# Where one context projection and two scratch stores stand in the written order of a four-layer cross-attention kernel

## Chip, cores and metric

One core of one Trainium2 chip. The metric is the device time of one execution in microseconds, lower is better; the median of several runs is what is compared.

## The reference, cut to what matters

```python
def _attn(q_in, kv_in, resid, wq, bq, wk, bk, wv, bv, g, be, scale_by_seq, apply_triu):   # layer L2
    q = _heads(q_in @ wq + bq); k = _heads(kv_in @ wk + bk); v = _heads(kv_in @ wv + bv)   # 16 heads of 8
    qk = jnp.einsum('bhqd,bhkd->bhqk', q, k)
    if scale_by_seq:
        qk = qk / jnp.sqrt(jnp.asarray(qk.shape[-1], qk.dtype))
    a = jax.nn.softmax(qk, axis=-1)
    if apply_triu:
        a = a * jnp.triu(jnp.ones((s, s), a.dtype))
    z = _merge_buggy(jnp.einsum('bhqk,bhkd->bhqd', a, v))     # (b,h,s,dh) reshaped to (b,s,h*dh)
    return _ln(resid + z, g, be)
...
x = _L0_xattn_ref(x, ctx_1024, ...)        # self-attention, cross-attention, gated feed-forward
x = _L1_xattn_ref(x, ctx_1024, ...)        # cross-attention, then a scan over 256 tokens
x = _L2_xattn_ref(ctx_1024, x, ...)        # self-attention (triangle), cross-attention, feed-forward
x = _L3_xattn_ref(x, ctx_1024, mask, ...)  # Q from rmsnorm(x), K and V from rmsnorm(ctx), out @ Wo, rmsnorm
```

Two batches, 256 query tokens, 512 context tokens, width 128. The reshape without a transpose in L2 mixes heads and tokens; the kernel does it by a store to a scratch in HBM and a load back.

## The kernel before

There are six attention layers, named SA0, CA0, CA1, SA2, CA2, CA3, and each runs for batch 0 and batch 1. These twelve are the units 0 to 11: SA2.0 and SA2.1 are units 6 and 7, CA2.0 and CA2.1 are 8 and 9, CA3.0 and CA3.1 are 10 and 11. A unit is cut into groups of four heads, numbered through the kernel: unit 8 has groups 28 to 31, unit 9 has 32 to 35, unit 10 has 36 to 39 and unit 11 has 40 to 43. The scan between CA1 and SA2 takes from about 243 to 380 us.

For a group with 512 keys the work is:

- `scores`: eight tiles of 128 queries x 512 keys on PE (line 836), and for each the row maximum on DVE (`rowmax`, line 1259). After the eighth, DVE makes the shift (`shift_p`, lines 1267 and 1269), PE turns it and it goes into a row of the query pack, by a DMA of SP, or by ACT for the first group of a unit.
- `step`: one per 128 keys, so four. PE computes the transposed scores of the four heads with the shift in it (line 872), ACT takes the exponential (line 1092). Steps are numbered through the kernel: unit 8 has 80 to 95, unit 9 has 96 to 111, unit 10 has 112 to 127, unit 11 has 128 to 143. Step 88 is the first of group 30.
- `values`: one per step, probabilities times values on PE (line 909).
- `drain` (ACT copies the sums), `finish` (PE turns them, line 948; DVE divides, lines 1278 and 1281).

After its last group a unit of SA2 or CA2 goes through a chain: `zstore` (two stores by SP, line 791), `zload` (line 797), `zadd` (DVE, line 1299), stats, `pow` (POOL), norm, a transpose `nT`, in CA2 also `relu` and `ffout` and two more norms (b, c), and at last the query of the unit after the next: `qproj` (PE, line 988), `qsplit` (DVE, three bf16 parts) and `qload` (six writes by SP, line 732). So unit 6 makes the query of unit 8, unit 7 that of 9, unit 8 that of 10, unit 9 that of 11. The context of a CA unit is taken by `cnorm` (four scalings on POOL), `cT` (PE line 976, ACT), `kproj` (PE 988, two copies on ACT), `krest` and `ksplit` (POOL and ACT), `kload` (seven writes by SP, lines 771 and 777 for unit 11) and `vproj` (PE 999, ACT).

All results that PE hands to another engine from `scores`, `shift`, `finish`, projections and transposes go through a ring of three PSUM banks, in the order of the list below; a bank is free again when its reader is done.

The order is a single list, `SCHED`, from which every engine's program is written; each engine then executes its part strictly in that order, and SP does so with its DMA issues. `schedule()` makes the list: it repeatedly takes, among the items whose needs are met, the one with the lowest cost, which is the time at which PE (or its first engine) could begin it by the durations in `parts()`, plus a share of idle time, less a constant for its kind. Score tiles may run ahead up to `AHEAD = 3` groups of the one whose `finish` was last listed. Context items get the constant `EXTRA_FIRST = -0.45`, so they count as 0.45 later than they are. `needs()` says what has to stand in the list ahead of what; it also adds pairs that no data demands.

Of the kernel before, what the change touches and what calls it, by code (L numbers as in the profile page):

```python
# [101 lines left out]
GROUP_AT = {ug: gi for gi, ug in enumerate(GROUPS)}  # L102
STEPS = [(gi, kt) for gi, (u, _) in enumerate(GROUPS) for kt in range(KEYS[UNITS[u][0]] // 128)]
STEP_AT = {s: n for n, s in enumerate(STEPS)}
# [33 lines left out]
def last_step(u):  # L138

    return max(n for n, (gi, _) in enumerate(STEPS) if GROUPS[gi][0] == u) + 1  # L140
# [75 lines left out]
def needs():  # L216
# [3 lines left out]
    def line(items, *first):  # L220
        before = list(first)
        for item in items:
            n.setdefault(item, []).extend(before)
            before = [item]

    last_group = lambda u: GROUP_AT[(u, HEADS[UNITS[u][0]] // 4 - 1)]
    last_values = lambda u: ("values", last_step(u) - 1)
# [69 lines left out]
        line([("vproj", 2 * CA2 + b)], last_values(2 * CA0 + b))  # L297
        line([("vproj", 2 * CA3 + b)], ("flag",))
    line([("kload", 10)], ("maskprep",))
    line([("kload", 11)], ("maskprep",), last_values(7))  # L300
    contexts = [4, 5, 10, 11]
    line([("ctxstats",)], ("kproj", 1))
    for i, u in enumerate(contexts):
# [36 lines left out]
def schedule():  # L340

    need = needs()
    done, free, ring, uses, out = {}, {}, [0.0] * RING, 0, []
    extra = {k for k in need if k[0] in ("kproj", "krest", "ksplit", "kload", "vproj", "cnorm", "cT", "ctxstats", "mod1", "mod2", "maskprep", "flag")
# [1288 lines left out]
```

## Time and profile before

| | us |
|---|---|
| median of 3 runs | 631.65 |
| the runs | 629.17, 631.65, 707.47 |
| the profiled execution | 627.04 |
| its span in the profile | 625.2 |
| mean granted TensorE clock in it | 0.929 of full |

The profiled execution is one of its own. Times of places in the program are given in microseconds from the start of its span. Unit 8's first scores are at 461.3, its step 88 at 489.2, unit 9's last values end at 531.8, unit 10's first scores are at 541.1, unit 11's at 579.8.

### The profile page before, as it was taken

Reading aid. Unit: us, or ns where it says so; the run is one execution under the profiler, and the core shown is the slowest. Engines: PE = TensorE matmul, PEld = TensorE weight load, DVE = VectorE, ACT = ScalarE, POOL = GpSimd, SP = SyncE. Lnnn points to the kernel's source line nnn. Section 1 sums busy time; section 2 is a strip of 40 time slices with the busy share of each in tenths; the row PEclk is TensorE's granted clock in tenths of the full one; section 3 lists DMA queues with packets and bytes.
Section 4 is the critical chain, followed back from the end, with each engine's and each line's share of the span. In section 5 each row is a group of like instructions: output and inputs, shape, how many; then the busy total and the mean of one; then the engine's idle time right before and its main releaser. Section 6 shows DMA issues by size and latency. Waiting matters only on the chain.

```text
span 625.2 us, 10254 instructions
## 1 busy us (share of the span) xinstructions
PE 531.3 (85%) x3840; PEld 278.2 (44%) x3856; DVE 307.8 (49%) x810; ACT 266.2 (43%) x578; POOL 123.9 (20%) x123
## 2 busy tenths in 40 slices
PE   4899888999898777999999999759878899499884
PEld 3565543346355333555555556425424334144332
DVE  4746489966376522000000001736567894587772
ACT  1246546564634362333333331335605557046553
POOL 9314501011110108800000000125721001010000
PEclk9999999999968798999999997769969999679997
DMA  5711310000220200000000000320141010200000
GB/s 139 305 49 41 80 53 25 2 3 2 77 51 8 69 2 1 1 1 0 1 2 0 1 1 3 95 59 3 18 84 21 17 19 2 42 2 22 6 10 10
DMA packets 41482, 20.77 MB, mean 33 GB/s; under 512 B 19464, under 2 KB 40521, under 8 KB 41290
## 3 DMA queue, kind: packets, MB, share of 16 engines
q1 hardware_dynamic: 38560, 15.43, 10.2%
q10 hardware_dynamic: 2872, 4.68, 2.1%
q8 instruction: 31, 0.51, 0.3%
q14 instruction: 19, 0.16, 0.1%
HBM read 6.54 MB, written 0.79 MB: 12 GB/s over the span
## 4 chain that ended last, share of the span: by engine, by line
PE 53%; DVE 22%; issue 7%; DMA 7%; ACT 5%; SPq 4%; POOL 1%; DVEq 0%; ACTq 0%; POOLq 0%
PE st_ps L917 13%; DVE rowmax L1259 13%; PE st_ps L929 9%; PE st_ps L872 7%; PE ring L836 5%; PE o_ps L909 5%; SPq L732 3%; DMA q_pack<-qp 2%; PE ring L813 2%; ACT probs_e L1092 2%; PE ring L988 2%; DMA q_pack<-shift_t 2%; PE ring L999 1%; PE ring L819 1%; DMA z_scratch<-attn 1%
## 5 line engine op out<-in xcount | busy, mean ns | idle before, releaser
L1259 DVE TENSOR_REDUCE rowmax<-ring 128x1 f32<-128x512 f32 (+1 forms) x288 | 183.5, 684 | 39.5 <-PE ring L836 29.6
L1092 ACT ACTIVATE probs_e<-st_ps 128x1024 f32<-128x1024 f32 x144 | 144.8, 1024 | 96.2 <-PE st_ps L872 80.2
L917 PE MATMUL st_ps<-dist_sb,idb_sb 128*128 128x512 bf16 x252 | 97.7, 394 | 0.1
L836 PE MATMUL ring<-k_odd,q_pack 96*128 96x256 bf16 (+1 forms) x224 | 67.2, 360 | 23.4 <-DMA q_pack<-qp 6.5
L1205 ACT ACTIVATE w_sb<-st_ps 64x2 f32<-64x2 f32 x255 | 42.2, 165 | 92.1 <-PE st_ps L929 92.1
L929 PEld LDWEIGHTS st_ps<-w_sb 64*64 64x64 f32 x508 | 47.7, 131 | 59.2 <-ACT w_sb L1205 59.2
L929 PE MATMUL st_ps<-w_sb 64*64 64x2 f32 x508 | 69.4, 204 | 4.2 <-ACT w_sb L1205 4.2
L1439 DVE TENSOR_TENSOR w_sb<-w_sb 64x512 f32<-64x512 f32 x1 | 0.7, 684 | 135.4 <-ACT w_sb L1205 135.4
L1478 POOL TENSOR_TENSOR rs<-ve,half 128x2 f32<-128x2 f32 x20 | 14.1, 706 | 261.8 <-DVE ve L1330 196.9
L872 PE MATMUL st_ps<-q_pack,k_odd 128*128 128x256 bf16 x320 | 56.9, 294 | 7.7 <-DMA q_pack<-shift_t 5.4
L836 PE MATMUL ring<-k_even,q_pack 96*128 96x512 bf16 x128 | 48.3, 407 | 6.8 <-DMA q_pack<-qp 3.7
L836 PEld LDWEIGHTS ring<-k_odd,q_pack 96*128 96x128 bf16 x224 | 21.1, 103 | 55.1 <-DVE rowmax L1259 22.6
L872 PEld LDWEIGHTS st_ps<-q_pack,k_odd 128*128 128x128 bf16 x320 | 30.4, 104 | 30.8 <-issue 9.6
L1495 POOL TENSOR_TENSOR kf<-kf,kp 128x512 f32<-128x512 f32 x8 | 9.3, 1159 | 175.0 <-ACT kf L1140 174.7
L909 PE MATMUL o_ps<-probs_e,v_even 128*16 128x256 f32 x512 | 39.4, 384 | 0.3
L872 PE MATMUL st_ps<-q_pack,k_even 128*128 128x256 bf16 x256 | 39.0, 278 | 0.3 <-ACT probs_e L1092 0.2
L1278 DVE RECIPROCAL rden<-ring 128x8 f32<-128x8 f32 x44 | 9.0, 204 | 60.2 <-PE ring L948 60.1
L872 PEld LDWEIGHTS st_ps<-q_pack,k_even 128*128 128x128 bf16 x256 | 22.4, 99 | 19.2 <-issue 10.4
L909 PE MATMUL o_ps<-probs_e,v_odd 128*16 128x256 f32 (+1 forms) x384 | 28.9, 385 | 0.6
L917 PEld LDWEIGHTS st_ps<-dist_sb,idb_sb 128*128 128x128 bf16 x268 | 25.9, 97 | 5.8 <-issue 0.9
L1103 ACT ACTIVATE q_pack<-ring 2x1024 bf16<-2x1024 bf16 x8 | 8.1, 1012 | 43.3 <-PE ring L849 43.3
L836 PEld LDWEIGHTS ring<-k_even,q_pack 96*128 96x128 bf16 x128 | 11.7, 98 | 31.7 <-DVE rowmax L1259 17.7
(186 smaller groups left out, 636.1 us busy)
## 6 DMA issues: line engine op xcount, KB each, us to landing
q_pack<-qp SPq DMA_DIRECT2D x72, 64.0 KB, 2.0
k_even<-kp SPq DMA_DIRECT2D x24, 128.0 KB
k_odd<-kp SPq DMA_DIRECT2D x24, 128.0 KB, 2.4
w_sb<-in_w ACTq DMA_DIRECT2D x1, 2048.0 KB
k_odd<-kp SPq DMA_DIRECT2D x18, 64.0 KB
tok_sb<-in_toks ACTq DMA_DIRECT2D x1, 832.0 KB, 7.7
q_pack<-shift_t SPq DMA_DIRECT2D x36, 4.0 KB
ctxT_sb<-in_ctx_t SPq DMA_DIRECT2D x1, 512.0 KB, 5.8
```

The costliest lines, as they stand in the source:

```text
L732: sp.dma_start(q_term(u, n)[:, 0:HEADS[layer] * T].rearrange("p (h t) -> p h t", t=T), qp[b][:, Q_TERM[n], :]).then_inc(q_landed[u], 16)
L813: pe.matmul(dst[:, i * 128:(i + 1) * 128], ones_row[:, :], row_sb[:, ROW[name], :], start=(i == 0), stop=False, skip_group_check=True)
L836: last = nc.tensor.matmul(to, q_rows(u, 0, rows_n)[:, h * T + qt * 128:h * T + (qt + 1) * 128], k_rows(u, 0, rows_n)[:, h * n_keys:(h + 1) ...
L872: last = nc.tensor.matmul(to, k_rows(u, 0, rows_n)[:, h * n_keys + kt * 128:h * n_keys + (kt + 1) * 128], q_rows(u, 0, rows_n)[:, h * T:(h ...
L909: last = nc.tensor.matmul(o_ps[32 * j:32 * j + wide, 0:T], v[:, kt, heads_of(gi)[j], :], e[:, j * T:(j + 1) * T], start=(kt == 0), stop=(k ...
L917: nc.tensor.matmul(st_ps[1][:, 0:512], idb_sb[:, :], dist_sb[:, :, :].rearrange("p t k -> p (t k)"), start=True, stop=True)
L929: nc.tensor.matmul(scan_ps[:, (t - 1) * B:t * B], W("at", S_STATE), G[:, t - 1, :], start=False, stop=(t == T - 1), skip_group_check=True) ...
L988: nc.tensor.matmul(dst[:, 0:src.shape[1]], W(f"{kind[0]}{layer}"), src, start=True, stop=True).then_inc(full(item), 1)
L1092: nc.scalar.activation(probs_e[n % 3][:, :], st_ps[n % 2][:, :], ACT.Exp, scale=exp_scale(STEPS[n][0])).then_inc(exp_done, 1)
L1205: nc.scalar.activation(G[:, t, :], scan_ps[:, (t - 1) * B:t * B], ACT.Silu).then_inc(scan_g, 1)
L1259: nc.vector.tensor_reduce(rowmax[gi % 2][:, qt, j0:j0 + n], src[:, :].rearrange("p (h k) -> p h k", h=n), AX_X, ALU.max)\
L1478: nc.gpsimd.tensor_tensor(rs[b][:, :], ve[b][:, :], half[:, 0:QT], ALU.pow).then_inc(chain_s[b], 1)
```

## The change

Nothing is computed otherwise; only `needs()` gets more pairs. The load of unit 11's keys must stand behind unit 7's `zload`. Unit 11's `cnorm` must stand behind step 82 (group 28, third step), its `cT` behind that and ahead of step 88 (group 30, first step), and its `ksplit` ahead of step 95 (group 31, last step). For units 7 and 9, `zstore` stands behind the next unit's `qload`, and `zadd` behind the next unit's first `shift`.

```diff
     line([("kload", 10)], ("maskprep",))
-    line([("kload", 11)], ("maskprep",), last_values(7))
+    line([("kload", 11)], ("maskprep",), last_values(7), ("zload", 7))
+    line([("cnorm", 11)], ("step", STEP_AT[(GROUP_AT[(8, 0)], 2)]))
+    line([("cT", 11), ("step", STEP_AT[(GROUP_AT[(8, 2)], 0)])])
+    line([("ksplit", 11), ("step", STEP_AT[(GROUP_AT[(8, 3)], 3)])])
+    for u in (7, 9):
+        line([("qload", u + 1), ("zstore", u)])
+        line([("zadd", u)], ("shift", GROUP_AT[(u + 1, 0)]))
     contexts = [4, 5, 10, 11]
```

The six added lines move every later line number by six. What follows from these pairs for the whole list comes out of `schedule()`; up to group 26's shift the lists are the same, and from there on nearly every item's place differs. Three places follow, in which L836 is L842, L872 is L878, L909 is L915, L948 is L954, L853 is L859, L976 is L982, L988 is L994, L999 is L1005, and for SP L732 is L738, L771 is L777, L777 is L783, L784 is L790, L791 is L797, L797 is L803.

SP around unit 7's stores, before. The two `z_scratch` rows are its `zstore`, the `k_odd` rows CA3.1's `kload`, `q_pack<-qp` query 8.

```order
L797 DMA z<-z_scratch 128x2x128
L732 DMA q_pack<-qp 8x16x256 x6
L771 DMA k_odd<-kp 8x16x512 x6
L777 DMA k_odd<-w_sb 1x16x512
L791 DMA z_scratch<-attn 128x16x8 x2
```

The same place now, to the key writes.

```order
L738 DMA q_pack<-qp 8x16x256 x6
L797 DMA z_scratch<-attn 128x16x8 x2
L803 DMA z<-z_scratch 128x2x128
L790 DMA q_pack<-shift_t 2x4x256 x2
L738 DMA q_pack<-qp 8x16x256 x6
L790 DMA q_pack<-shift_t 2x4x256 x3
L777 DMA k_odd<-kp 8x16x512 x6
L783 DMA k_odd<-w_sb 1x16x512
```

The stores stand right behind query 8's six writes, and the seven writes of CA3.1's keys have moved behind query 9 and three more shifts.

PE from unit 8's group 29 values to step 88 (the `x8` row of L872 is steps 88 and 89), before.

```order
L909 MATMUL o_ps<-probs_e,v_even 16x256 x8
L853 MATMUL ring<-idb_sb,shift_p 8x128 x2
L836 MATMUL ring<-k_even,q_pack 128x512
L909 MATMUL o_ps<-probs_e,v_even 16x256 x4
L836 MATMUL ring<-k_even,q_pack 128x512 x2
L948 MATMUL ring<-id_sb,o_sb 128x128 x2
L836 MATMUL ring<-k_even,q_pack 128x512 x2
L872 MATMUL st_ps<-q_pack,k_even 128x256 x8
```

The same place now, up to CA3.1's value projection.

```order
L915 MATMUL o_ps<-probs_e,v_even 16x256 x4
L842 MATMUL ring<-k_even,q_pack 128x512
L954 MATMUL ring<-id_sb,o_sb 128x128 x2
L859 MATMUL ring<-idb_sb,shift_p 8x128 x2
L842 MATMUL ring<-k_even,q_pack 128x512 x10
L859 MATMUL ring<-idb_sb,shift_p 8x128 x2
L842 MATMUL ring<-k_even,q_pack 128x512 x6
L982 MATMUL ring<-id_sb,cn 128x128 x4
L859 MATMUL ring<-idb_sb,shift_p 8x128 x2
L878 MATMUL st_ps<-q_pack,k_even 128x256 x8
L994 MATMUL ring<-cT,w_sb 128x512
L878 MATMUL st_ps<-q_pack,k_even 128x256 x4
```

Steps 88 and 89 now stand behind `cT` and behind the score tiles of all groups up to 33, where before they stood in the middle of group 31's tiles.

DVE at the first scores of unit 10 (`rowmax`) and the addition of unit 9 (`r<-z,X`), before.

```order
L1259 TENSOR_REDUCE rowmax<-ring 128x1 x3
L1299 TENSOR_TENSOR r<-z,X 128x256
L1259 TENSOR_REDUCE rowmax<-ring 128x1 x3
L1317 BN_STATS stats<-r 128x6 x2
```

The same place now (L1259 is L1265, L1299 is L1305).

```order
L1265 TENSOR_REDUCE rowmax<-ring 128x1 x8
L1273 TENSOR_SCALAR shift_p<-rowmax 128x2x4
L1275 SCALAR_TENSOR_TENSOR shift_p<-rowmax,shift_p 128x2x4
L1265 TENSOR_REDUCE rowmax<-ring 128x1 x4
L1305 TENSOR_TENSOR r<-z,X 128x256
```

The addition stands behind twelve tiles of unit 10 and its first shift, where three tiles stood ahead of it.

## Rows read from the trace of the kernel before

**Rows 1.** The page: the span, and PE's and the other engines' busy time.

```profile
span 625.2 us, 10254 instructions
...
PE 531.3 (85%) x3840; PEld 278.2 (44%) x3856; DVE 307.8 (49%) x810; ACT 266.2 (43%) x578; POOL 123.9 (20%) x123
```

**Rows 2.** Windows: span, length, busy us and instructions by engine, clock, DMA.

```profile
396.00:400.00 4.00, 1.88 (x10) 0.72 (x8) 2.49 (x7) 1.77 (x3) 0.66 (x1) 1.00 0.36 98
400.00:407.00 7.00, 5.85 (x28) 2.93 (x28) 5.86 (x13) 3.49 (x4) 1.64 (x2) 0.51 0.35 94
...
461.00:472.00 11.00, 9.88 (x31) 3.46 (x31) 8.30 (x15) 2.03 (x3) 0.00 (x0) 0.53 0.48 85
...
500.00:515.00 15.00, 13.86 (x116) 5.51 (x119) 13.79 (x31) 8.02 (x11) 0.00 (x0) 1.00 0.14 11
515.00:532.00 17.00, 16.08 (x164) 7.07 (x158) 8.01 (x37) 12.87 (x18) 3.30 (x5) 1.00 0.04 10
```

**Rows 3.** SP's issues by start and length in us, 459 to 535.

```profile
459.74 3.89 SPq L771 DMA_DIRECT2D k_odd<-kp  x6
...
464.30 3.50 SPq L791 DMA_DIRECT2D z_scratch<-attn  x2
...
533.38 1.30 SPq L791 DMA_DIRECT2D z_scratch<-attn  x2
```

**Rows 4.** DVE's timeline, the addition of unit 7 (idle before it in brackets).

```profile
473.11 0.43 DVE L1299 TENSOR_TENSOR r<-z,X 128x256 f32<-128x256 f32 x1 [2.27 <-DMA z<-z_scratch]
```

**Rows 5.** PE's timeline, CA3.1's context inside SA2.1.

```profile
442.79 0.60 PE L976 MATMUL ring<-id_sb,cn 128*128 128x128 f32 x4
...
444.54 1.02 PE L988 MATMUL ring<-cT,w_sb 128*128 128x512 f32 x2
445.40 1.05 PE L999 MATMUL ring<-w_sb,cT 128*128 128x128 f32 x8
```

**Rows 6.** DVE's timeline, norm and cast of query 8, norm of unit 7.

```profile
451.00 1.65 DVE L1340 TENSOR_SCALAR nrm<-r,mv,rs 128x128 f32<-128x128 f32 x2 [1.62 <-POOL rs L1478]
...
456.01 1.25 DVE L1381 CAST qp<-qr 128x256 bf16<-128x256 f32 x1
...
477.83 0.60 DVE L1340 TENSOR_SCALAR nrm<-r,mv,rs 128x128 f32<-128x128 f32 x2
```

**Rows 7.** DVE's timeline, score maxima and shifts of CA2.

```profile
475.75 0.17 DVE L1269 SCALAR_TENSOR_TENSOR shift_p<-rowmax,shift_p 128x8 bf16<-128x8 f32 x1
...
493.74 3.08 DVE L1259 TENSOR_REDUCE rowmax<-ring 128x1 f32<-128x512 f32 x5 [0.17 <-PE ring L836]
...
497.24 0.17 DVE L1269 SCALAR_TENSOR_TENSOR shift_p<-rowmax,shift_p 128x8 bf16<-128x8 f32 x1
```

**Rows 8.** PE's timeline, steps, scores, values and query 10's projection.

```profile
489.22 1.04 PE L872 MATMUL st_ps<-q_pack,k_even 128*128 128x256 bf16 x8
...
495.07 0.60 PE L836 MATMUL ring<-k_even,q_pack 96*128 96x512 bf16 x2
...
517.19 0.61 PE L872 MATMUL st_ps<-q_pack,k_even 128*128 128x256 bf16 x4
...
518.29 0.61 PE L872 MATMUL st_ps<-q_pack,k_even 128*128 128x256 bf16 x4
...
529.97 1.81 PE L909 MATMUL o_ps<-probs_e,v_even 128*16 128x256 f32 x24
```

**Rows 9.** PE's timeline, the first work of units 10 and 11.

```profile
533.86 0.70 PE L988 MATMUL ring<-XT,w_sb 128*128 128x256 f32 x2 [0.56 <-ACT XT L1117]
541.10 3.19 PE L836 MATMUL ring<-k_odd,q_pack 96*128 96x512 bf16 x6 [6.55 <-DMA q_pack<-qp]
...
551.00 1.91 PE L872 MATMUL st_ps<-q_pack,k_odd 128*128 128x256 bf16 x8
...
572.77 0.67 PE L988 MATMUL ring<-XT,w_sb 128*128 128x256 f32 x2 [0.27 <-ACT XT L1117]
...
579.76 0.82 PE L836 MATMUL ring<-k_odd,q_pack 96*128 96x512 bf16 x3
```

## The prediction, made before the change was run

> **What bounds the kernel now.** I read the page first: a span of 625.2 us with PE busy for 531.3 of them [rows 1]. The execution that the profile shows took 627.04 us, so 1.8 us lie around the span. Everything up to the end of SA2.0 stands in the same order in both kernels; the first instruction that differs, CA3.1's context scaling on POOL, comes shortly before 440 us, so only the last 190 us can change. The windows [rows 2] show what limits each piece of them. From 461 to 515 DVE is almost always at a score maximum (`rowmax`), and PE is nearly as full; from 515 to 532 there are no scores left for this stretch, PE is busy for 16.08 of 17 us and DVE for 8.01. So CA2 has two parts: one at DVE's pace (one score tile after another), one at PE's pace (step, values, step, values). Both resources have little slack, and an order that leaves one idle while the other works loses time.
>
> Three more readings. At the end of SA2.1, SP issues CA3.1's six key writes at 459.74 for 3.89 us, then the mask row, and only then SA2.1's stores at 464.30 [rows 3]. DVE then stands still for 2.27 us before the addition at 473.11, for want of `z` [rows 4]. And between units 9 and 10, and 10 and 11, PE waits for the next query: its projection is at 533.86 and the first scores at 541.10; at 572.77 and 579.76 for the last unit [rows 9].
>
> **CA3.1's context leaves SA2.1.** Off PE go the transposes (0.60), the key projection (1.02) and the value projection (1.05), 2.67 us of records [rows 5]; off ACT and POOL their copies. They stood in the chain that leads to query 8: `z` landed, additions, norm, transpose, projection, six writes. Much of that chain waits for POOL and for PE's place in the queue and not for this work. Walking the new queues with the durations above, I get the last query write 0.9 us earlier; the ends are 0 (all hidden) and -2.7 (all of it on the path). I take -0.9, nearer to hidden, since the wait for `z` comes before most of it and stays.
>
> On POOL the four context scalings are now queued behind unit 6's `tok`, ahead of unit 7's `pow`. Nothing they wait for is new, so they run about 454 to 457, while DVE splits query 8. DVE operations at such places are slow: the norm of unit 6 took 1.65 us for two, where two of unit 7's took 0.60, and the cast took 1.25 us, where POOL was busy [rows 6]. The third part of the query goes out only as the sixth write, over 3 us after the first, so I price this at 0; ends 0 and +1. The Trainium skill (SBUF — State Buffer, "SBUF: two separate sides") says that VectorE and GpSimd share a port pair as an exclusive lock and that the loser fully blocks; by that rule the delay could be a whole scaling, and the sum would rise by at most that 1 us if it fell on the last part.
>
> **SA2.1's stores.** With the key writes gone from ahead of them, the stores go out right behind query 8's writes, about 4.5 us earlier (464.30 - 459.74 [rows 3]). The addition stands after DVE's first shift as before, one score tile earlier. `z` is then there, and the stall of 2.27 [rows 4] goes: -2.3, ends -2.3 and 0 (if the landing is slower). DVE is the limiting engine there, so this counts in full.
>
> **CA2.0: step 88 waits for the context.** The new needs put `cT` of CA3.1 ahead of step 88 (the first of unit 8's third head group). In the order that results, this `cT` is not taken early: PE's queue has 48 score tiles of units 8 and 9 ahead of step 88, against 31 before. PE executes in order and has three banks, each freed by DVE, so those 17 tiles cannot pass faster than DVE's 0.60 us (five in 3.08 with overlapping ends [rows 7]). Before, step 88 began at 489.22 [rows 8]. Now: the second shift of the unit was ready at 475.92 [rows 7], less 0.9 and 2.3 is 472.7. From there to the shift after the 48th tile DVE has 32 tiles x 0.60 = 19.2; four shifts of 0.55 with their wait = 2.2; unit 7's norm and query 9's split 3.3; two head groups finished, 0.5 each, 1.0; waits 1.0 (the same work for 24 tiles, 20.4 by that sum, took 21.5, from 475.92 to 497.41 [rows 7]). Sum 26.7, ready at 499.4; step 88 at 499.9, 10.7 later.
>
> What of this comes back? The tiles drawn ahead are missing later, and PE can run dense. From step 88 to values 111, PE's own work is 24 step-and-values pairs of 1.10 (steps at 517.19, 518.29 [rows 8]) = 26.4; 16 tiles of 0.22 (two in 0.60, one in 0.38) = 3.5; shifts and finishes 2.3; CA3.1's context at its spacing 2.5; unit 8's transposes, relu and output 2.2: 36.9. Before, the same stretch had 33 tiles and no context: 38.3 by that sum, and it took 42.6 (489.22 to 529.97 + 1.81 [rows 8]), 4.3 of it waits, mostly at DVE's pace. Now DVE isn't in the way, so I allow 1.8 of waits; ends 0 and 4. 499.9 + 38.7 = 538.6, against 531.8: +6.8 (ends +5.0, +9).
>
> **Chain of unit 8.** Its norm "b" now stands behind a finish on DVE, and `ffout` one pair (1.1) further back; the last norm then comes about 2.2 us later against the last values than before. Ends 0 and +3; I take +2.2. The store of unit 9 now follows query 10's writes instead of preceding them; the old place cost SP nothing, as its issues were over at 534.68 [rows 3], while the projection began at 533.86 [rows 9] and DVE has to copy it first. I count no gain. Unit 10's first scores come 9.0 later, at 550.1.
>
> **Chain of unit 9.** Its store, once before query 10's six writes, starts some 5.7 us later; its addition is behind 12 tiles of unit 10 instead of 3: 9 x 0.60 + a shift 0.55 + waits = 6.5 later. The chain then ends in query 11's projection, which PE reaches after steps to 125 and values to 122, before after 122 and 119: three pairs more, 3.3. Walking ring banks and DVE's queue, I find about 1.7 more of waits for banks (finish, relu and `ffout` take turns with the scores). So +5.0; ends 3.3 and 6.5. All else of unit 10 is done by then, and PE stands until the query lands: the 7.0 from projection to scores stay as they are [rows 9].
>
> **The tail.** In unit 11 the last tile on PE is followed by 12 values and 9 steps, before by 9 and 8: 3 x 0.56 + 0.54 = 2.2; DVE has one finish (0.5) less in its way. +1.6, ends 0 and 2.2.
>
> **Sum.** 9.0 + 5.0 + 1.6 = 15.6 on the profiled execution of 627.04: 642.6. The two lower runs shown are 629.17 and 631.65, 2 to 4.6 above the profiled one; I add 3: **646 us**, 2.3% over the median of 631.65. A measurement of this kernel can tell about 2% from no change, 619 to 644.3.
>
> **Rivals.**
> (1) *The early scores are prepaid in full: no change.* What decides is when step 88 starts. If PE's dense work of 36.9 must end at 531.8, it has to start by 494.9. That would need DVE to get through 17 tiles in less than the queue allows, or SA2.1 to end some 4 us earlier than I have it. If besides the chains of units 8 and 9 find their cover (their waits hidden in unit 10's), only 2 to 8 us remain: 632 to 641 with the 3 added. For it: waits of 4.3 us in the old order to win back. Against it: the ring, which no engine can overtake. Chance 0.30.
> (2) *Faster.* The stall of 2.27 and the full 2.67 are won, and the clock, which was 0.53 of full from 461 to 472 [rows 2], is up earlier. With query 8 early enough the low stretch would shrink by half, 3 us more; 8 us in all, and the late start of step 88 would have to cost nothing. 627 - 8 + 3 = 622. Chance 0.06.
> (3) *The clock falls in the score stretch: slower still.* From 487 to 499 PE has 16 tiles and two shifts, no steps: about 4 us of work in 12. After 396 to 400, with 1.88 us busy in 4, the granted clock stood at 0.51, the level of 1.2 GHz, up to 407 [rows 2]. If that happens here, the steps from 88 on start slow: two steps took 1.91 us at that level [rows 9] and 1.04 at full [rows 8]. With 4 to 8 us of the stream at it, 2 to 4 are lost: 648 to 650. The Trainium skill (TensorE: Matmul & The Clock Gate, "Part 1: The HAM clock gate") puts it that "the default state is throttled, and activity releases the throttle"; by it a thinned-out PE queue is the danger here, and the time would be this rival's. Chance 0.20.
> (4) *The change doesn't do what it says*: the stores don't land earlier, as the writes of query 8 still go first; the stall stays. +2.3: 648, inside the forecast's own spread.
>
> **Chances.** Forecast (640 to 650, rival 4 in it) 0.44, rival 1 0.30, rival 2 0.06, rival 3 0.20. The forecast's own spread lies on both sides of 644.3, two thirds of it above: 0.30 and 0.14. Slower by over 2%: 0.30 + 0.20 = 0.50; within 2%: 0.14 + 0.30 = 0.44, of which I give 0.01 to faster; faster 0.07. The range: below, rival 1 at 633; above, rival 3 with the upper ends of the terms, 656.
>
> **What would show it.** The DVE stall before unit 7's addition gone; step 88 at 499 to 501, with PE's idle time between 487 and 499 ended by `rowmax`, and ACT almost idle for 10 us; values 111 at 537 to 540; unit 10's first scores at 549 to 552, unit 11's at 590 to 594; the span 638 to 643. I am wrong if step 88 starts by 495, if unit 10's chain isn't what unit 11 waits for, or if something before 440 moves.

## The result, and the profile after

The changed kernel takes 648.40 us, median of four executions (646.95 to 649.64); the kernel before, run again beside it, 630.45 (629.17 to 707.47, four). The ratio is 1.0291 [1.0251, 1.033]: 2.9% slower (in brackets, here and below, the 95% interval). Single executions such as the one of 707.47 us fall in a slower state with a lower granted clock, whatever the order; the ratios leave them out. The profiled execution took 646.95 us with a span of 645.1, so 1.85 lie around it as before, and its mean granted clock is 0.908 where it was 0.929. From 625.2 to 645.1 are 19.9 us to explain.

The page of the changed kernel, its first lines:

```profile
span 645.1 us, 10254 instructions
...
PE 544.1 (84%) x3840; PEld 281.8 (44%) x3856; DVE 307.2 (48%) x810; ACT 266.5 (41%) x578; POOL 123.9 (19%) x123
```

DVE, ACT and POOL work as long as before [rows 1]. PE's records are 12.8 us longer with the same number of instructions; the lower clock is the likely reason, and the rest is waiting.

Since the stretch up to the scan's end differs between single executions with the same order (it ends at 379.8 to 386.4 in the profiles of this case), I set all profiles to one instruction, the scan's last operation on DVE, at 379.9 before and 380.8 after. From there, by the starts of the rows, in us:

| | unit 8's first scores | step 88 | last values of unit 9 end | unit 10's first scores | query 11's projection | last PE work ends |
|---|---|---|---|---|---|---|
| before | 81.4 | 109.3 | 151.9 | 161.2 | 192.9 | 239.7 |
| after | 80.0 | 122.2 | 162.7 | 172.9 | 209.2 | 258.7 |
| difference | -1.4 | +12.9 | +10.8 | +11.7 | +16.3 | +19.0 |

Two steps carry it: 13 us at step 88, of which the dense stretch gives 2.1 back, and some 7 at unit 9's addition and behind it. With the 0.9 before the common instruction this is the whole difference.

The windows of the changed kernel (span, length, busy us and instructions by engine, clock, DMA):

```profile
461.00:472.00 11.00, 10.21 (x31) 3.49 (x30) 8.69 (x17) 2.34 (x3) 0.00 (x0) 0.50 0.15 20
...
488.00:500.00 12.00, 9.36 (x31) 2.11 (x30) 11.05 (x24) 1.13 (x3) 0.00 (x0) 0.70 0.07 19
500.00:510.00 10.00, 9.23 (x54) 4.87 (x53) 2.33 (x6) 6.35 (x9) 1.16 (x1) 0.67 0.00 0
...
527.00:544.00 17.00, 15.36 (x156) 6.87 (x153) 7.09 (x34) 12.55 (x18) 2.92 (x5) 1.00 0.03 10
```

From 488 to 500 DVE is busy for 11.05 of 12 us, ACT for 1.13, and the granted clock sinks to a mean of 0.70; at 500 to 515 it was 1.00 before [rows 2]. Then DVE has 2.33 of 10 us to do. First one engine alone, then the others: that is the shape of a stream whose steps have been put behind its scores.

PE's timeline of the changed kernel around step 88:

```profile
497.66 3.20 PE L842 MATMUL ring<-k_even,q_pack 96*128 96x512 bf16 x6
500.94 1.08 PE L982 MATMUL ring<-id_sb,cn 128*128 128x128 f32 x4
502.72 0.37 PE L859 MATMUL ring<-idb_sb,shift_p 128*8 128x128 bf16 x2 [0.69 <-DVE shift_p L1275]
503.02 1.89 PE L878 MATMUL st_ps<-q_pack,k_even 128*128 128x256 bf16 x8
504.70 1.91 PE L994 MATMUL ring<-cT,w_sb 128*128 128x512 f32 x2
```

Steps 88 and 89 (the `x8` row) begin at 503.02, 13.8 after the 489.22 of [rows 8], 0.9 of which lie ahead of the common instruction. They take 1.89 us where they took 1.04, and the context transposes ahead of them 1.08 where they took 0.60 [rows 5]: the level of 1.2 GHz.

DVE's timeline of the changed kernel, unit 7's addition and statistics, and the last shift ahead of step 88:

```profile
469.85 0.42 DVE L1305 TENSOR_TENSOR r<-z,X 128x256 f32<-128x256 f32 x1
470.18 0.68 DVE L1265 TENSOR_REDUCE rowmax<-ring 128x1 f32<-128x512 f32 x1
471.95 1.29 DVE L1265 TENSOR_REDUCE rowmax<-ring 128x1 f32<-128x512 f32 x2 [1.08 <-PE ring L842]
473.16 0.48 DVE L1323 BATCH_NORM_STATS2 stats<-r 128x6 f32<-128x128 f32 x2
...
475.06 0.17 DVE L1275 SCALAR_TENSOR_TENSOR shift_p<-rowmax,shift_p 128x8 bf16<-128x8 f32 x1
...
496.92 5.07 DVE L1265 TENSOR_REDUCE rowmax<-ring 128x1 f32<-128x512 f32 x8
...
502.40 0.17 DVE L1275 SCALAR_TENSOR_TENSOR shift_p<-rowmax,shift_p 128x8 bf16<-128x8 f32 x1
```

The addition no longer waits for `z` and comes 3.3 us earlier than in [rows 4]. But the second shift of the unit, 475.06, is only 0.7 earlier than in [rows 7], or 1.6 counted from the common instruction, and 1.2 of these it already has at the unit's first shift (85.9 in place of 87.2). Between the two shifts DVE saves the stall of 2.27 and pays for it twice: it waits 1.1 us longer for score tiles (0.54 and 1.08, where the kernel before has one wait of 0.53), and unit 7's statistics, 0.8 us with what belongs to them, now stand ahead of the second shift, where they stood behind it.

SP's issues of the changed kernel, where [rows 3] had key writes ahead of the stores:

```profile
454.91 4.07 SPq L738 DMA_DIRECT2D q_pack<-qp  x6
459.02 1.57 SPq L797 DMA_DIRECT2D z_scratch<-attn  x2
463.78 0.36 SPq L803 DMA_DIRECT2D z<-z_scratch  x1
```

The stores go out 5.3 us earlier than at 464.30, right behind query 8's writes, and the load behind them 4.8 us after their first issue; before it was 6.8 (464.30 to 471.05).

PE's timeline at the ends of units 8 and 9 in the changed kernel:

```profile
541.72 1.81 PE L915 MATMUL o_ps<-probs_e,v_even 128*16 128x256 f32 x24
...
546.55 0.70 PE L994 MATMUL ring<-XT,w_sb 128*128 128x256 f32 x2 [0.56 <-ACT XT L1123]
553.74 2.60 PE L842 MATMUL ring<-k_odd,q_pack 96*128 96x512 bf16 x5 [6.49 <-DMA q_pack<-qp]
...
590.04 0.60 PE L994 MATMUL ring<-XT,w_sb 128*128 128x256 f32 x2
...
597.01 0.60 PE L842 MATMUL ring<-k_odd,q_pack 96*128 96x512 bf16 x2 [0.60 <-DMA q_pack<-qp]
```

From projection to scores both units need 7.0 to 7.2 us as in [rows 9]. From unit 10's first scores to unit 11's it is 43.3 us where it was 38.7, and from there to the end 42.4 where it was 39.8.

### The profile page after: what moved, and what is told of

Its sections match the earlier page's. It is cut to its first block, busy times and chain, and to the rows that moved or that the text cites. A ratio compares the mean times of both kernels' runs of the same rounds, so it can differ in the third digit from the quotient of the medians.

```text
span 645.1 us, 10254 instructions
## 1 busy us (share of the span) xinstructions
PE 544.1 (84%) x3840; PEld 281.8 (44%) x3856; DVE 307.2 (48%) x810; ACT 266.5 (41%) x578; POOL 123.9 (19%) x123
## 4 chain that ended last, share of the span: by engine, by line
PE 58%; DVE 22%; ACT 6%; issue 6%; DMA 4%; SPq 3%; DVEq 0%; POOL 0%; ACTq 0%; POOLq 0%
DVE rowmax L1265 14%; PE st_ps L923 12%; PE st_ps L935 8%; PE st_ps L878 8%; PE ring L842 6%; PE o_ps L915 6%; SPq L738 3%; PE ring L994 3%; DMA q_pack<-qp 3%; PE ring L819 2%; ACT probs_e L1098 2%; PE ring L1005 2%; PE ring L954 1%; PE o_ps L904 1%; PE ring L855 1%
## 5 line engine op out<-in xcount | busy, mean ns | idle before, releaser
L1265 DVE TENSOR_REDUCE rowmax<-ring 128x1 f32<-128x512 f32 (+1 forms) x288 | 183.6, 684 | 44.1 <-PE ring L842 34.2
L842 PE MATMUL ring<-k_odd,q_pack 96*128 96x256 bf16 (+1 forms) x224 | 69.8, 372 | 23.1 <-DMA q_pack<-qp 12.1
L878 PE MATMUL st_ps<-q_pack,k_odd 128*128 128x256 bf16 x320 | 57.1, 294 | 5.0 <-DMA q_pack<-shift_t 3.7
L842 PE MATMUL ring<-k_even,q_pack 96*128 96x512 bf16 x128 | 51.4, 438 | 10.7 <-DMA q_pack<-qp 7.3
L842 PEld LDWEIGHTS ring<-k_odd,q_pack 96*128 96x128 bf16 x224 | 21.8, 105 | 55.5 <-DVE rowmax L1265 23.4
L878 PEld LDWEIGHTS st_ps<-q_pack,k_odd 128*128 128x128 bf16 x320 | 30.8, 104 | 28.1 <-issue 11.5
L878 PE MATMUL st_ps<-q_pack,k_even 128*128 128x256 bf16 x256 | 40.5, 286 | 0.5 <-ACT probs_e L1098 0.5
L915 PE MATMUL o_ps<-probs_e,v_even 128*16 128x256 f32 x512 | 40.0, 388 | 0.3
L878 PEld LDWEIGHTS st_ps<-q_pack,k_even 128*128 128x128 bf16 x256 | 23.2, 102 | 21.0 <-issue 12.4
L842 PEld LDWEIGHTS ring<-k_even,q_pack 96*128 96x128 bf16 x128 | 12.0, 100 | 41.1 <-DVE rowmax L1265 19.4
L915 PE MATMUL o_ps<-probs_e,v_odd 128*16 128x256 f32 (+1 forms) x384 | 29.4, 390 | 0.5
```

Source lines behind the costliest of these rows:

```text
L842: last = nc.tensor.matmul(to, q_rows(u, 0, rows_n)[:, h * T + qt * 128:h * T + (qt + 1) * 128], k_rows(u, 0, rows_n)[:, h * n_keys:(h + 1) ...
L878: last = nc.tensor.matmul(to, k_rows(u, 0, rows_n)[:, h * n_keys + kt * 128:h * n_keys + (kt + 1) * 128], q_rows(u, 0, rows_n)[:, h * T:(h ...
L915: last = nc.tensor.matmul(o_ps[32 * j:32 * j + wide, 0:T], v[:, kt, heads_of(gi)[j], :], e[:, j * T:(j + 1) * T], start=(kt == 0), stop=(k ...
L1265: nc.vector.tensor_reduce(rowmax[gi % 2][:, qt, j0:j0 + n], src[:, :].rearrange("p (h k) -> p h k", h=n), AX_X, ALU.max)\
```

## The experiments

My theory after the result: (a) nearly 12 us come from the two deadlines of the context, `cT` ahead of step 88 and `ksplit` ahead of step 95, because `schedule()` ranks context items below score tiles and so lists them, and the steps behind them, after every tile that may run ahead; (b) some 6 come from unit 9's addition; (c) the earlier stores of unit 7 are worth little. The rivals: the context's work in the dense stretch is what costs, wherever the steps stand; the clock's fall is the cause and not a symptom; the stores of unit 9, now behind query 10's writes, hold up its chain. All positions below are counted from the common instruction and stand against the kernel before; the ratios too are against it.

**Unit 9's pairs alone**, in the kernel before:

```diff
+    for u in (9,):
+        line([("qload", u + 1), ("zstore", u)])
+        line([("zadd", u)], ("shift", GROUP_AT[(u + 1, 0)]))
```

> Before, with the two pairs for unit 9 alone (its stores behind query 10's writes, its addition behind unit 10's first shift); CA3.1's context and unit 7 stay as before. Theory (the costs add up, chain of unit 9): everything up to unit 10's first scores as before; unit 11's query projection then comes 17 to 18 us less 12.6 later, that is 4.6, and the tail adds 1.6 to 2.7: +6 to +7.5 us, ratio 1.010 to 1.012. Rival (the chain of unit 9 only moved because unit 8's and 9's steps were late): within 1 us of before.

Measured 636.00 us, 1.0102 [1.007, 1.0134]. Up to unit 10's first scores nothing moves (-0.2); query 11's projection is 3.2 late; the last PE work 6.9. Unit 11's first scores are 3.1 late, so 3.8 us more are lost behind them. The windows and then PE's timeline of this kernel:

```profile
592.00:605.00 13.00, 11.35 (x46) 4.23 (x45) 10.35 (x25) 3.97 (x4) 0.69 (x1) 0.54 0.03 10
```

```profile
598.68 1.78 PE L839 MATMUL ring<-k_odd,q_pack 96*128 96x512 bf16 x3
600.25 1.91 PE L875 MATMUL st_ps<-q_pack,k_odd 128*128 128x256 bf16 x8
```

The clock stands at the level of 1.2 GHz for most of these 13 us. Before, unit 10's values stood between unit 11's first tiles (eight matmuls each at 580.51, 581.39 and 582.49) and the clock was 1.00 from 580 to 594; now the addition has made unit 11's query so late that all of unit 10's are done first, and the tiles run alone. So (b) is real and has a second half that I had not priced.

**The addition's pair alone**, without the stores' pair:

```diff
+    for u in (9,):
+        line([("zadd", u)], ("shift", GROUP_AT[(u + 1, 0)]))
```

> Before, with the one pair that puts unit 9's addition behind unit 10's first shift; its stores stay ahead of query 10's writes. Theory (the addition's place delays the chain, the stores' does not): the whole +6 to +7 of both pairs for unit 9, ratio 1.009 to 1.012. Rival (the stores' later start is the delay): within 2 us of before.

635.72 us, 1.0085 [1.0051, 1.0119]; query 11's projection +3.5, the end +7.2. With the addition's pair alone the whole cost of (b) is there. The stores' place adds nothing that shows, as predicted, and that rival falls.

**The context alone**, the changed kernel without the pairs of units 7 and 9:

```diff
-    for u in (7, 9):
-        line([("qload", u + 1), ("zstore", u)])
-        line([("zadd", u)], ("shift", GROUP_AT[(u + 1, 0)]))
```

> After, without the four pairs on stores and additions: CA3.1's context and its key load as in the change, units 7 and 9 as before. Theory (step 88 behind 48 score tiles is the main cost): step 88 at 502 to 506, the clock down before it, unit 10's first scores 11 to 15 us later than before, no more lost after that: +11 to +15 us. Rival (the context costs little by itself, the loss needs both halves): below +6.

645.34 us, 1.0227 [1.0183, 1.0271]. Step 88 is 17.8 late, unit 10's first scores 16.2 (11 to 15 were expected), and from there to the end nothing more is lost (15.8). By the ratios this costs 14.3 us; together with unit 9's 6.4 that makes 20.7, against 18.3 for the whole change. The difference of 2.4 is no wider than the intervals allow, so the timing doesn't show it. The traces show one of the kind: without unit 7's pairs the unit's second shift comes 99.7 us after the common instruction, with them 94.3, and before the change 95.9. So what unit 7's pairs are worth depends on what stands behind them.

**Later key load alone.** In the kernel before, only the load of the keys and unit 7's pairs; CA3.1's context stays in SA2.1:

```diff
-    line([("kload", 11)], ("maskprep",), last_values(7))
+    line([("kload", 11)], ("maskprep",), last_values(7), ("zload", 7))
+    for u in (7,):
+        line([("qload", u + 1), ("zstore", u)])
+        line([("zadd", u)], ("shift", GROUP_AT[(u + 1, 0)]))
```

> Before, with unit 11's key load put behind unit 7's scratch load and the two pairs for unit 7; the context stays in SA2.1, unit 9 as before. Theory as predicted: the stall of 2.27 us before unit 7's addition goes and VectorE wins it: -2.3 us. Rival, as the changed kernel's trace suggests: VectorE then waits for score tiles that TensorE makes at 1.2 GHz, and 0 to 1 us are left of it: -1 to 0.

629.96 us, 1.0014 [0.9985, 1.0043]. The second shift is 0.8 earlier and step 88 1.6, and by unit 9's last values this is gone (+0.6), by the end +1.1. DVE's timeline of this kernel, around the addition:

```profile
470.02 1.29 DVE L1262 TENSOR_REDUCE rowmax<-ring 128x1 f32<-128x512 f32 x2 [0.54 <-PE ring L839]
471.22 0.41 DVE L1302 TENSOR_TENSOR r<-z,X 128x256 f32<-128x256 f32 x1
471.56 0.68 DVE L1262 TENSOR_REDUCE rowmax<-ring 128x1 f32<-128x512 f32 x1
472.93 1.29 DVE L1262 TENSOR_REDUCE rowmax<-ring 128x1 f32<-128x512 f32 x2 [0.69 <-PE ring L839]
```

No wait for `z` here, but two for score tiles, and the statistics have moved ahead of the second shift as in the changed kernel. Taking away the stall of 2.27 us [rows 4] in this way gains nothing that the timing shows, where 2.3 us had been expected.

**One deadline off**, `cT` ahead of step 88:

```diff
-    line([("cT", 11), ("step", STEP_AT[(GROUP_AT[(8, 2)], 0)])])
```

> After, without the one pair that puts the context's transposes ahead of step 88; all other pairs kept. 30 score tiles then stand ahead of step 88 where the change has 48 and before has 31. Theory: step 88 back at 488 to 490, values 111 at 531 to 534 (2.5 us of context work on TensorE in CA2), unit 9's chain still late: +5 to +9 us against before, 11 to 14 less than after. Rival (the work that was moved into CA2 is what costs, wherever it stands): +14 or more.

649.21 us, 1.0297 [1.0253, 1.0341]: the expectation missed. PE's timeline of this kernel:

```profile
510.75 0.39 PE L841 MATMUL ring<-k_even,q_pack 96*128 96x512 bf16 x1 [0.21 <-DVE rowmax L1264]
511.44 0.63 PE L981 MATMUL ring<-id_sb,cn 128*128 128x128 f32 x4 [0.30 <-DVE rowmax L1264]
...
513.50 2.07 PE L993 MATMUL ring<-cT,w_sb 128*128 128x512 f32 x2
...
516.88 1.04 PE L877 MATMUL st_ps<-q_pack,k_even 128*128 128x256 bf16 x8
```

Step 88 is back (-2.6), but `cT` is listed behind all 56 tiles, and the `x8` row at 516.88 is steps 95 and 96. The second deadline does there what the first did at step 88. The last values of unit 9 end 12.6 late, so for the time it doesn't matter which step stands behind the tiles.

**Both deadlines off:**

```diff
-    line([("cT", 11), ("step", STEP_AT[(GROUP_AT[(8, 2)], 0)])])
-    line([("ksplit", 11), ("step", STEP_AT[(GROUP_AT[(8, 3)], 3)])])
```

> After, without both pairs that make a step wait for unit 11's context (the transposes ahead of step 88, the key split ahead of step 95); unit 11's scaling stays behind step 82 and the other pairs stay. Without the first pair alone the wait only moved from step 88 to step 95. Theory: the context then is listed when the score tiles are through, and no step stands behind it; the last values of unit 9 come 151.9 + 2.5 (context work on TensorE) = 154 to 156 us after the scan, unit 9's chain still costs its 6 to 7: +8 to +11 us against before, 8 to 11 less than after. Rival (work moved into CA2 costs this much wherever it stands): unit 9's last values at 161 or later, +15 or more.

635.47 us, 1.0093 [1.0056, 1.0129], which is unit 9's share alone (1.0102). Unit 9's last values end 5.4 late, with the context in the stream, but unit 10's first scores are only 1.9 late. PE's timeline of this kernel, the last values of unit 9 (L913) and query 10's projection (L992):

```profile
535.98 0.70 PE L992 MATMUL ring<-XT,w_sb 128*128 128x256 f32 x2
536.61 0.62 PE L913 MATMUL o_ps<-probs_e,v_even 128*16 128x256 f32 x8
...
543.08 5.59 PE L840 MATMUL ring<-k_odd,q_pack 96*128 96x512 bf16 x10 [4.83 <-DMA q_pack<-qp]
```

The projection, which hangs on unit 8 and not on unit 9, is listed ahead of the last values here, where it stood behind them before. It comes 2.0 late, and the scores with it: part of the context's time in CA2.0 goes into the wait for the query's writes.

**`cT` early**, one more pair on top of the change:

```diff
+    line([("cT", 11), ("scores", GROUP_AT[(8, 3)], 1)])
```

> After, with one pair more: the context's transposes must also stand ahead of the second score tile of group 31. The order then has 28 score tiles ahead of step 88, and nothing is taken out. Theory (the steps' place behind the tiles is the cost, not the context): step 88 at 104 to 109 us after the scan, the clock stays up, unit 9's last values at 154 to 156, +8 to +11 us against before. Rival (the context costs by itself): unit 9's last values stay at 161 or more.

648.52 us, 1.0294 [1.0255, 1.0332]; missed again in the time. Step 88 is 3.1 early. PE's timeline of this kernel:

```profile
508.50 0.39 PE L843 MATMUL ring<-k_even,q_pack 96*128 96x512 bf16 x1 [0.21 <-DVE rowmax L1266]
509.19 1.10 PE L995 MATMUL ring<-cT,w_sb 128*128 128x512 f32 x2 [0.30 <-DVE rowmax L1266]
...
511.16 1.16 PE L1006 MATMUL ring<-w_sb,cT 128*128 128x128 f32 x8
512.16 1.04 PE L879 MATMUL st_ps<-q_pack,k_even 128*128 128x256 bf16 x8
...
531.39 0.69 PE L826 MATMUL ring<-id_sb,nrm 128*128 128x128 f32 x2 [2.58 <-DVE nrm L1347]
```

Now the key projection `kproj` is the item that is ranked last: it stands behind the 56th tile and starts at 509.19, and step 95 waits for it until 512.16. Unit 8's chain, which starts after step 95's values, comes so late that PE stands 2.58 us for its norm at 531.39.

**All three in time.** `cT`, `kproj` and `ksplit` get places of their own, and unit 9 its old ones:

```diff
+    line([("cT", 11), ("scores", GROUP_AT[(8, 3)], 1)])
...
+    line([("kproj", 11), ("scores", GROUP_AT[(8, 3)], 4)])
+    line([("ksplit", 11), ("scores", GROUP_AT[(9, 0)], 4)])
-    for u in (7, 9):
+    for u in (7,):
```

> After, with the context made to stand early enough for the steps that wait for it: its transposes also ahead of the second score tile of group 31, its key projection ahead of the fifth, its key split ahead of the fifth tile of group 32; and the two pairs on stores and additions for unit 7 alone, unit 9 as before. 28 tiles stand ahead of step 88 and 50 ahead of step 96, as before the change. Theory (all the loss is the steps behind the tiles, plus unit 9's addition): the context costs its 2.5 us of TensorE in CA2 and gives back some of it in SA2.1; unit 9's last values at 152.5 to 156 us after the scan, 0 to +4 us against before. Rival (the context in CA2, or the moved key load, costs by itself): +8 or more.

629.97 us, 1.0013 [0.999, 1.0037]. This is the whole context inside CA2.0, and the timing cannot tell it from the kernel before; in the profile the last values of unit 9 are 2.3 late and the last PE work 2.1, about what its own PE time comes to. The work is the same as in the changed kernel; only 28 and 50 tiles stand ahead of steps 88 and 96 in place of 48 and 54. So the rival that the context's work is what makes the loss falls. The windows of this kernel:

```profile
488.00:500.00 12.00, 10.16 (x76) 4.53 (x74) 8.83 (x21) 7.29 (x12) 2.31 (x2) 1.00 0.16 45
500.00:510.00 10.00, 9.04 (x76) 3.59 (x77) 8.92 (x19) 5.41 (x8) 0.00 (x0) 1.00 0.21 44
```

From 488 to 500 ACT is busy for 7.29 us where it had 1.13, and the clock stays at 1.00.

**The clock held**, idle products on PE behind 17 of the score tiles of the changed kernel:

```diff
                     scores(item[1], item[2])
+                    if (31, 7) <= item[1:] <= (33, 7):
+                        keep_clock(1)
```

> After, with one unused 128 x 512 bf16 product on TensorE behind each of the 17 score tiles from the last of group 31 to the last of group 33 (its result is overwritten and read by nobody). Theory: about 2 us of after's loss are the clock that fell there; the granted clock stays at 2.4 GHz from unit 9's scores to step 88, the two steps, key projection and transposes there run at full rate, and 1.5 to 3 us come back. Rival: the added products delay score tiles, or the clock falls all the same: 0 or slower.

645.87 us, 1.0256 [1.0218, 1.0294]. The windows of this kernel:

```profile
488.00:500.00 12.00, 9.94 (x48) 2.85 (x40) 11.15 (x25) 1.13 (x3) 0.00 (x0) 1.00 0.05 14
500.00:510.00 10.00, 8.48 (x76) 4.46 (x75) 1.76 (x5) 8.06 (x12) 2.19 (x2) 1.00 0.01 2
```

The clock is 1.00 where it was 0.70 and 0.67, but step 88 comes at the same place (+13.2), since DVE sets it; only the steps after it run faster, and the end is 1.6 us earlier than in the changed kernel. By the medians it is 2.5 us; the intervals overlap, so the size of the clock's share isn't settled. With the clock up the kernel is still 2.6% slower than before: the wait is the cause, the clock a symptom with a small price of its own.

**The clock held in unit 11's tail**, on top of unit 9's pairs alone: six idle products ahead of unit 11's first tile, one behind each tile from (40, 0) to (41, 3).

```diff
+                    if item[1:] in {(40, 0): 6}:
+                        keep_clock({(40, 0): 6}[item[1:]])
                     scores(item[1], item[2])
+                    if (40, 0) <= item[1:] <= (41, 3):
+                        keep_clock(1)
```

> Before with both pairs for unit 9, and unused 128 x 512 bf16 products on TensorE: six ahead of unit 11's first scores, one behind each score tile up to the fourth of group 41. Both pairs alone cost 3.1 us up to unit 11's first scores and 3.8 after them, where the granted clock was down for 13.7 us. Theory: of the 3.8, about 2 are the clock, the rest is the longer tail of steps: the clock stays up and the end comes 41 to 42 us after unit 11's first scores, not 43.6. Rival (it is all order): 43 or more.

Only one of its executions, 632.95 us, can be compared, so it has no ratio. Its windows:

```profile
584.00:598.00 14.00, 11.49 (x69) 5.00 (x68) 12.03 (x28) 4.25 (x5) 0.69 (x1) 1.00 0.03 9
598.00:610.00 12.00, 10.02 (x81) 3.87 (x78) 10.72 (x24) 5.28 (x8) 0.00 (x0) 1.00 0.01 3
```

From unit 11's first scores to the end it takes 41.0 us in place of 43.6, and 39.8 before. Not all of the 2.6 is the clock's: the six idle products run until 584.6, and the first scores come 7.5 us behind their projection in place of 6.9. From the projection to the end it is 48.5 us in place of 50.5. So of the 3.8 lost in the tail about 2.0 look like the clock and 1.8 the order. This rests on single profiles.

**The clock held in the kernel before**, in the two stretches in which it is low there:

```diff
+                    if item[1:] in {(28, 0): 6, (36, 0): 26}:
+                        keep_clock({(28, 0): 6, (36, 0): 26}[item[1:]])
                     scores(item[1], item[2])
+                    if (28, 0) <= item[1:] <= (29, 3) or (36, 0) <= item[1:] <= (37, 3):
+                        keep_clock(1)
```

> Before, with unused 128 x 512 bf16 products on TensorE at the starts of units 8 and 10: 6 and 26 ahead of their first scores, where TensorE waits 2.5 and 6.5 us for the query writes, and one behind each score tile up to the fourth of the second group. If they hold the clock, the two low stretches (10.2 and 17.1 us) go, with shift, first steps and scores in them at full rate: 2 to 4 us faster than before, ratio 0.994 to 0.997. Rival (VectorE sets the pace there at either clock): no change; or slower by 1 to 2, if the 26 products run on past the landing of the query.

629.12 us, 1.0002 [0.9974, 1.0029]. The windows of this kernel:

```profile
461.00:472.00 11.00, 9.31 (x48) 3.44 (x48) 8.21 (x15) 2.46 (x3) 0.00 (x0) 1.00 0.50 90
534.00:554.00 20.00, 16.07 (x79) 6.51 (x77) 12.39 (x31) 3.90 (x6) 2.15 (x3) 1.00 0.20 34
```

The clock from 461 to 472 goes from 0.53 [rows 2] to 1.00, and the timing shows no gain, where 2 to 4 us were expected (1.6 at most lie within the interval; this profile ends 2.1 earlier than the other from the common instruction). In the first stretch DVE's timeline of this kernel shows where the gain went:

```profile
467.75 3.08 DVE L1263 TENSOR_REDUCE rowmax<-ring 128x1 f32<-128x512 f32 x5
473.97 0.43 DVE L1303 TENSOR_TENSOR r<-z,X 128x256 f32<-128x256 f32 x1 [3.14 <-DMA z<-z_scratch]
```

DVE gets its five tiles without a wait and then stands 3.14 us for `z`, where it stood 2.27 [rows 4]: with the clock up, the stall takes the time, and with the stall gone, as in the later key load, the waits for tiles at half clock take a part of it. Each was tried with the other left in place. Both removed at once in the kernel before was not run, so what the two are worth together is open. The second stretch wasn't taken apart.

**The context in the gap.** The one place where PE waits long for nothing else is ahead of unit 10's scores. In the changed kernel, in place of the two deadlines, and with the load of the keys behind unit 9's `zload` and unit 7's pairs alone:

```diff
-    line([("kload", 11)], ("maskprep",), last_values(7), ("zload", 7))
+    line([("kload", 11)], ("maskprep",), last_values(7), ("zload", 7), ("zload", 9))
...
-    line([("cT", 11), ("step", STEP_AT[(GROUP_AT[(8, 2)], 0)])])
-    line([("ksplit", 11), ("step", STEP_AT[(GROUP_AT[(8, 3)], 3)])])
+    line([("qproj", 10), ("cT", 11), ("kproj", 11), ("vproj", 11), ("scores", GROUP_AT[(10, 0)], 0)])
-    for u in (7, 9):
+    for u in (7,):
```

> Unit 11's context in the 6.5 us in which TensorE waits for query 10: transposes, key and value projection behind query 10's projection and ahead of unit 10's first scores, its key writes behind unit 9's scratch load; no step waits for it. Unit 7's two pairs stay, unit 9's are out. Theory: neither SA2.1 nor CA2 pays for the 2.5 us of context any more, so unit 9's last values come at 150 to 152 us after the scan, and the end 0 to 3 us earlier than before: ratio 0.995 to 1.0. Rival: the copies and the key split on ScalarE, VectorE's neighbours and the ring hold up unit 10's first scores, or unit 8's early gain is given back as it was with the late key load alone: 1.0 to 1.004.

629.41 us, 1.0006 [0.9978, 1.0033]. PE's timeline of this kernel:

```profile
535.51 0.70 PE L993 MATMUL ring<-XT,w_sb 128*128 128x256 f32 x2 [0.56 <-ACT XT L1122]
536.05 0.60 PE L981 MATMUL ring<-id_sb,cn 128*128 128x128 f32 x4
537.43 1.12 PE L993 MATMUL ring<-cT,w_sb 128*128 128x512 f32 x2 [0.78 <-ACT cT L1130]
538.39 1.05 PE L1004 MATMUL ring<-w_sb,cT 128*128 128x128 f32 x8
542.54 1.46 PE L841 MATMUL ring<-k_odd,q_pack 96*128 96x512 bf16 x3 [3.10 <-DMA q_pack<-qp]
```

The context fits into the wait for query 10 with 3.10 us to spare, and unit 10's first scores are 0.9 earlier. It gains nothing that a timing can tell, from the kernel before or from the context in CA2.0 with places of its own.

## Why the prediction came out as it did

The time, 648.4, is 2.4 above the forecast and inside the range; slower by over 2% had the chance of 0.50. That it came so near is in part luck: terms that were too small by 5.9 us in all were set off by 1.7 in the two chains and by 1.5 of the 3 us added for the median. The parts did not all hold.

**Step 88.** Right in its mechanism: the wait was put at the 17 tiles drawn ahead, at DVE's pace, and the marks are there (PE's idle time from 487 to 500 ended by `rowmax` or shifts, ACT 1.13 of 12 us). The experiments with the deadlines show that it is the steps' place and not the work. From the second shift to the shift after the 48th tile I had 26.7 and it took 27.3. Step 88 came at 503.0 and not 499.9, mostly since that stretch started from 475.2 and not from 472.7. What I had not seen is that step 95 holds the same trap: both deadlines have to go.

**SA2.1's stores and the context leaving.** I counted -0.9 for the context, and unit 8's first scores came 1.4 earlier, its first shift 1.2; so that term held, and the delay by POOL that I had priced at 0 doesn't show (query 8's cast took 0.29 us where it had taken 1.25). The step that failed is the stores', -2.3 "in full", since DVE is the limiting engine there. The stall went, the stores left 5.3 us earlier, and still from the first shift to the second it took only 0.4 us less (8.3 in place of 8.7): 1.1 came back as longer waits for tiles from PE, at a granted clock of about half, and 0.8 as unit 7's statistics ahead of the second shift, whose new place I had left out of the sum. With the key load and unit 7's pairs alone the time stays at 1.0014 [0.9985, 1.0043], although step 88 is 1.6 earlier. Why such a lead is lost again up to the end wasn't taken apart.

**Rival 3, the clock.** It came true, and as a part of the forecast's case and not beside it, since its condition, tiles without steps, was already in the forecast: the granted clock was 0.70 and 0.67 from 488 to 510, steps 88 and 89 took 1.89 us. I had priced it at 2 to 4; holding the clock gave 1.6 in the profile and 2.5 in the medians. The Trainium skill (TensorE: Matmul & The Clock Gate, "Part 1: The HAM clock gate") calls the throttled state the default that activity lifts; the trace agrees, with 0.70 while PE had score tiles alone and 1.00 from 510 to 544, when steps and values ran again. In the kernel before, two low stretches could be lifted without a gain that the timing shows (1.0002), so a low clock is not yet a cost.

**The dense stretch.** From step 88 to the last values of unit 9 I had 38.7 (36.9 and 1.8 of waits); it took 40.5, with 0.85 and 0.9 us of the 1.8 in the two rows at half clock.

**Chain of unit 8.** +2.2 forecast, +0.9 measured (from the last values to unit 10's scores, 10.2 after 9.3). **Chain of unit 9.** +5.0 forecast, +4.6 measured; unit 9's pairs alone show 3.1 to 3.2 of it, the rest needs the other parts and was not taken apart. The stores' place costs nothing, as counted. **The tail.** +1.6 forecast, +2.6 measured; the clock at 1.2 GHz in unit 11's scores was missing from my sum, and in unit 9's pairs alone it was about half of what the tail lost.

On the profiled execution the misses are 2.5 at the front (0.9 of it ahead of the common instruction and so not the change's), 0.6 up to the shift, 1.8 in the dense stretch, -1.3 and -0.4 in the chains and 1.0 in the tail, 4.2 of the 4.35 between 642.6 and 646.95. The 3 us that I added for the median were 1.45, so 2.8 remain between the sum of 645.6 and the 648.4. The gain at the front also lacks a test: what an earlier `z` is worth when PE runs at full clock. Rival 1 (all prepaid) falls on step 88's time; rival 2 did not come; rival 4 is excluded by the issue times.

## What to carry to other kernels

A deadline on an item that a list scheduler ranks low does not bring the item forward; it pulls the critical item behind it, past everything that may run ahead, and the next deadline on the same chain does it again. Read in the new order what stands ahead of the two waiting steps, and give each item of the chain its own early place, or a gap in which the bounding engines wait anyway. A stall taken from the limiting engine counts only as far as its supplier can keep up, at the clock that the supplier then has, and as far as no other work moves up into the gap; where two causes hide each other, removing one shows nothing.

## What the runs showed of the hardware

- In a stretch of score tiles alone the granted clock fell: 0.70 from 488 to 500 with 31 PE instructions in 12 us, against 1.00 in the same window with 48 (one idle product behind each of 17 tiles).
- Half the clock can be free where TensorE is not waited for: a granted clock of 1.00 in place of 0.53 over 11 us, and in place of 0.57 over 20, changed the time by a ratio of 1.0002 [0.9974, 1.0029]. Two steps took 1.89 us at the lower level in place of 1.04.
- From the first issue of the two small scratch stores to the issue of the load behind them it was 4.8 us in the changed kernel (459.02 to 463.78). With six key writes ahead of them it was 6.8 (464.30 to 471.05), and they also started 5.3 us later.
- Single executions whose order is the same up to there differ by up to 6.6 us at the common instruction (379.8 to 386.4); spans alone would have put unit 9's cost at 13.5 us (638.7 against 625.2) where the timing shows 6.4.
